# A four-layer network in one kernel: routing with stationary routers, and the work around the routing of two layers in joint blocks

## What was changed

**Routers as stationary operands.** The router, padded to 32 columns, is the stationary operand and a tile of 512 tokens the moving one. Four tiles write their logits to four partition quarters of one bank; ScalarE copies the bank out, and four transposes turn it so that tokens lie on partitions again.

**Routing and dispatch in one part.** `route` now also turns the tokens (TensorE, copied out by ScalarE), ten tiles before the first count and six behind it, and GpSimd scatters all tokens of the first choice as soon as their rows stand (`placed`), then those of the second. In layer 1 this part joins the block of tables, norm and mixer; the tables wait for `routed`, when rows and token copies are all there.

**Layer 2.** The norm's block also loads the weights of the scan, the routing and the experts. The next block holds centring, projection, routing, scatters, and then the scan's norm and weight products. The experts' hidden values, the collected rows and `ln2m` use the token buffer as their place, since the first residual buffer already holds the scan's input.

**Zeros.** `x_slots` is filled with zeros once, in eight stores between the fetches of layer 0, and no longer before each routing.

The core of the diff (padding of the routers by the host, and edits that only follow from these, are left out):

```diff
@@ -291,6 +294,11 @@
                 if i >= 2:
                     sp.wait_ge(gated, i - 1)
                 sp.dma_start(xt[:, i % 2], x_in[:, tile(i)]).then_inc(x_ready[i % 2], 16)
+                if i == 2:
+                    sp.wait_ge(zeroed, 1)
+                if 2 <= i < 2 + CLEARS:
+                    sp.dma_start(rows_out[i - 2], zeros[:].unsqueeze(1).broadcast_to([P, 4, TILE])).then_inc(cleared, 16)
+            sp.wait_ge(cleared, CLEARS * 16)
 
...
+            G.memset(zeros[:], 0.0).then_inc(zeroed, 1)
             squares(0)
...
         @block.scalar
         def _(act):
+            act.wait_ge(*after)
             nc.scalar.activation(mag[:], w["log_decay"], ACT.Sigmoid).then_inc(mag_ready, 1)
...
-def route(nc, tag, w, router, x_in, topk, capacity, slots, x_slots, weight=None):
+def route(nc, tag, w, router, x_in, tok, topk, capacity, slots, x_slots, counts, inside, weight=None, free=None, x_ready=None):
+
+    NG = NT // 4
+    R = 6
+    EARLY = 10
     with ExitStack() as ctx:
-        ps_l = ctx.enter_context(nc.psum_tensor(tag + "_psl", [P, NBLK, E8], F32))
-        ps_c = ctx.enter_context(nc.psum_tensor(tag + "_psc", [P, NBLK, E8], F32))
-        ps_t = ctx.enter_context(nc.psum_tensor(tag + "_pst", [P, NBLK, E8], F32))
+        ps = ctx.enter_context(nc.psum_tensor(tag + "_ps", [P, R, TILE], F32))
+        ps_l = ps[:, 2:6].rearrange("p g (b e) -> p (g b) e", e=32)[:, :, 0:E8]
+        ps_c, ps_t = (counts[:, n].rearrange("p (b e) -> p b e", e=E8) for n in range(2))
+        lgs = sb("lgs", [P, 2, TILE])
...
-            for b in range(NBLK):
-                last = nc.tensor.matmul(ps_l[:, b], x_in[:, b * P:(b + 1) * P], router, start=True, stop=True)
-            last.then_inc(logits, 1)
-            for k in range(topk):
+
+            def turn_logits(g):
+                pe.wait_ge(moved, g + 1)
+                at = ps[:, 2 + g].rearrange("p (j c e) -> p j c e", j=4, e=32)
+                for c in range(4):
+                    mm = nc.tensor.transpose(at[:, :, c], lgs[:, g % 2, c * P:(c + 1) * P], w["eye"])
+                mm.then_inc(logits_turned, 1)
+
+            def turn_tokens(t):
+                if t < 2:
+                    pe.wait_ge(moved, NG)
+                elif t < R:
+                    pe.wait_ge(exp_in, 1)
+                else:
+                    pe.wait_ge(copied, t - R + 1)
+                for s in range(4):
+                    b = t * 4 + s
+                    mm = nc.tensor.transpose(ps[:, t % R, s * P:(s + 1) * P], x_in[:, b * P:(b + 1) * P], w["eye"])
+                mm.then_inc(turned, 1)
+
+            def count(k):
                 pe.wait_ge(mask_ready, k + 1)
                 flat = mask[:].rearrange("p b e -> p (b e)")
-                nc.tensor.matmul(ps_c[:].rearrange("p b e -> p (b e)"), w["tri"], flat, start=True, stop=True)
-                nc.tensor.matmul(ps_t[:].rearrange("p b e -> p (b e)"), w["ones"], flat, start=True, stop=True)\
-                    .then_inc(counted, 1)
-
-        zeros = sb("zeros", [P, 16 * P])
+                nc.tensor.matmul(counts[:, 0], w["tri"], flat, start=True, stop=True)
+                nc.tensor.matmul(counts[:, 1], w["ones"], flat, start=True, stop=True).then_inc(counted, 1)
+
+            if free is not None:
+                pe.wait_ge(*free)
+            for g in range(NG):
+                for j in range(4):
+                    if x_ready is not None:
+                        pe.wait_ge(x_ready, g * 4 + j + 1)
+                    if g >= 2:
+                        pe.wait_ge(moved, g - 1)
+                    mm = nc.tensor.matmul(ps[j * 32:(j + 1) * 32, g % 2], router, x_in[:, tile(g * 4 + j)], start=True, stop=True)
+                mm.then_inc(logits, 1)
+                if g:
+                    turn_logits(g - 1)
+            turn_logits(NG - 1)
+            for t in range(EARLY):
+                turn_tokens(t)
+            count(0)
+            for t in range(EARLY, NT):
+                turn_tokens(t)
+            for k in range(1, topk):
+                count(k)
...
+        @block.scalar
+        def _(act):
+            for g in range(NG):
+                act.wait_ge(logits, g + 1)
+                if g >= 2:
+                    act.wait_ge(logits_turned, g - 1)
+                nc.scalar.copy(lgs[:, g % 2], ps[:, g % 2]).then_inc(moved, 1)
+            act.wait_ge(exp_in, 1)
+            nc.scalar.activation(sc[:], t1[:], ACT.Exp).then_inc(exp_done, 1)
+            for t in range(NT):
+                act.wait_ge(turned, t + 1)
+                nc.scalar.copy(tok[:, t * 4:t * 4 + 4], ps[:, t % R].rearrange("p (b c) -> p b c", c=P)).then_inc(copied, 1)
 
         @block.gpsimd
         def _(pool):
-            nc.gpsimd.memset(zeros[:], 0.0).then_inc(zeroed, 1)
-
-        @block.sync
-        def _(sp):
-            sp.wait_ge(zeroed, 1)
-            out = x_slots.rearrange("(i p s) c -> p i (s c)", p=P, s=16)
-            for i in range(n_slots // (16 * P)):
-                sp.dma_start(out[:, i], zeros[:]).then_inc(filled, 16)
-            sp.wait_ge(filled, n_slots // (16 * P) * 16)
-
-        @block.scalar
-        def _(act):
-            act.wait_ge(exp_in, 1)
-            nc.scalar.activation(sc[:], t1[:], ACT.Exp).then_inc(exp_done, 1)
+            for k in range(topk):
+                pool.wait_ge(placed, k + 1)
+                for b in range(NBLK):
+                    if k == 0:
+                        pool.wait_ge(copied, b // 4 + 1)
+                    at = slots[:, k * NBLK + b:k * NBLK + b + 1]
+                    nc.gpsimd.indirect_dma_start(x_slots, bass.IndirectOffsetOnAxis(ap=at, axis=0), tok[:, b], None,
+                                                 bounds_check=last_slot, oob_is_err=False).then_inc(sent, 16)
+            pool.wait_ge(sent, topk * NBLK * 16)
...
+                dve.sem_inc(placed, 1)
...
+            dve.wait_ge(copied, NT)
+            dve.sem_inc(routed, 1)
+        return routed, 1
...
-            route(nc, "r1", w, w["router"], xn, 2, N // E8, slots, x_slots, weight)
-                copied = dispatch(nc, "ds1", w, xn, rows_of(x), slots, x_slots, stage)
-                ready = eigen_tables(nc, w, *tables, stage, copied)
+                with nc.psum_tensor("r1_counts", [P, 2, TILE], F32) as counts:
+                    routed = route(nc, "r1", w, w["router"], xn, rows_of(x), 2, N // E8, slots, x_slots, counts, stage, weight=weight)
+                ready = eigen_tables(nc, w, *tables, stage, routed)
...
-            with pe.Fori(0, NT // U) as i:
-                for j in range(U):
-                    pe.wait_ge(done, i * U + j + 1)
-                    nc.tensor.matmul(ps[:, j], w["W_proj"], xn[:, tile(i * U + j)], start=True, stop=True).then_inc(ready, 1)
+            for t in range(NT):
+                if t >= 2:
+                    pe.wait_ge(done, t - 1)
...
-    layernorm(nc, "ln2", x, xn, w0, keep=x_d)
-    with ExitStack() as ctx:
-        w = ctx.enter_context(weights(nc, groups, "route", w0))
-        w = ctx.enter_context(weights(nc, groups, "experts2", w))
-        b1c = ctx.enter_context(nc.sbuf_tensor("l2_b1c", [P, E8 * 4], F32))
-        slots = ctx.enter_context(nc.sbuf_tensor("l2_slots", [P, NBLK], mybir.dt.uint32))
-        tok = ctx.enter_context(nc.sbuf_tensor("l2_tok", [P, NBLK, P], F32))
-        w2 = w["w2"].rearrange("p (m c) -> p m c", c=P)
-        centre_experts(nc, w, w["w1"], b1c)
-        project_tokens(nc, w, xn, x)
-        route(nc, "r2", w, w["W_gate"], x, 1, 2 * N // E8, slots, x_slots)
-        dispatch(nc, "ds2", w, x, tok, slots, x_slots)
-        experts_norm(nc, w, w["w1"], b1c, w2, x_slots, y_slots, x)
-        collect(nc, w, y_slots, slots, tok, x)
-        layernorm(nc, "ln2m", x, x, w, w["moe_g"], w["moe_b"])
-        load(nc, "g_kept", [(g_d, x)])
-    with weights(nc, groups, "mamba2", w0) as w:
-        layernorm(nc, "ln2a", xn, padded_tile(r0), w, w["ln1_g"], w["ln1_b"])
+    with ExitStack() as scan:
+        parts = scan_parts(nc, scan, False)
         with ExitStack() as ctx:
-            parts = scan_parts(nc, ctx, False)
-            mamba_weights(nc, w, groups["once2"][0], r0, parts)
-            mamba(nc, w, parts, False, r0, xn, xn, bc_d)
+            with joint(nc) as stage:
+                w = scan.enter_context(weights(nc, groups, "mamba2", w0, stage))
+                we = ctx.enter_context(weights(nc, groups, "route", w0, stage))
+                we = ctx.enter_context(weights(nc, groups, "experts2", we, stage))
+                layernorm(nc, "ln2", x, xn, w0, keep=x_d, inside=stage)
+            b1c = ctx.enter_context(nc.sbuf_tensor("l2_b1c", [P, E8 * 4], F32))
+            mean = ctx.enter_context(nc.sbuf_tensor("l2_mean", [P, 2, E8], F32))
+            slots = ctx.enter_context(nc.sbuf_tensor("l2_slots", [P, NBLK], mybir.dt.uint32))
+            tok = ctx.enter_context(nc.sbuf_tensor("l2_tok", [P, NBLK, P], F32))
```

(17 more changed lines are left out.)

131 lines of the change are left out of this document (59 added, 72 removed).

## The program it belongs to

```
logits = x @ router                       # 8192 x 8
p      = softmax(logits)
for k in range(topk):
    e    = argmax(p)                      # ties: the lowest expert
    rank = position of the token among those that chose e
    row  = e * topk * capacity + k * capacity + rank   # beyond capacity: dropped
    x_slots[row] = x                      # a scatter
```

## The kernel as it stood

| | us |
|---|---|
| median of 3 runs | 5388.18 |
| lowest and highest | 5381.73, 5389.06 |
| profiled execution | 5370.82 |
| its span, first to last instruction | 5369.2 |
| busy: TensorE, VectorE, ScalarE, GpSimd | 3905.4, 3699.0, 2520.4, 2821.4 |

### Its profile

How to read it: one execution, slowest core, us unless ns; L and a number is a source line. 1 busy time by engine, 2 the same in 40 slices (tenths; PEclk the granted TensorE clock), 3 DMA queues, 4 the chain that set the end, 5 groups by cost and what they waited for, 6 DMA issues and landing times. The chain is left out here.

```text
span 5369.2 us, 48185 instructions
## 1 busy us (share of the span) xinstructions
PE 3905.4 (73%) x13409; PEld 1816.7 (34%) x13472; DVE 3699.0 (69%) x5358; ACT 2520.4 (47%) x3866; POOL 2821.4 (53%) x2138
## 2 busy tenths in 40 slices
PE   4444466999529935888788778998958877777776
PEld 1111232764315622333333244554323322222222
DVE  5999766125227625999999754544433499999999
ACT  3444321334208815666666334444326555555554
POOL 2666446017154451999999330110002288888887
PEclk7777667999659968999999888999978899989999
DMA  1000211212311112444444143231030244444443
GB/s 46 8 8 8 99 68 41 68 54 79 135 47 54 46 43 77 160 155 154 154 157 153 62 91 43 42 42 22 0 107 8 75 134 136 135 136 138 138 138 99
DMA packets 160162, 451.51 MB, mean 84 GB/s; under 512 B 28310, under 2 KB 51672, under 8 KB 156208
## 3 DMA queue, kind: packets, MB, share of 16 engines
q1 hardware_dynamic: 141168, 396.48, 23.8%
q0 software_dynamic: 18752, 52.26, 2.8%
HBM read 367.84 MB, written 81.26 MB: 84 GB/s over the span
## 5 line engine op out<-in xcount | busy, mean ns | idle before, releaser
L1557 ACT ACTIVATE mb_h<-m_dt,m_a_neg 128x512 f32<-128x512 f32 x1024 | 665.1, 682 | 722.2 <-DVE m_hc L1710 547.6
L1421 PE MATMUL mb_y<-m_hc,m_diag_y 128*128 128x512 f32 x1024 | 548.1, 670 | 270.4 <-POOL m_hc L1637 157.6
L1701 DVE TENSOR_TENSOR_SCAN mb_h<-mb_h,m_u 128x1024 f32<-128x1024 f32 x320 | 734.0, 2294 | 10.4
L1658 POOL TENSOR_TENSOR m_u<-m_bsb,m_dtx 128x1024 f32<-128x1024 f32 x256 | 596.0, 2358 | 20.8 <-DVE mb_h L1701 13.9
L1421 PE MATMUL mb_y<-m_hc,w_common 128*128 128x512 f32 x1024 | 491.7, 619 | 150.3 <-DVE m_hc L1710 88.5
L1658 POOL TENSOR_TENSOR m_u<-m_bsb,m_xs 128x1024 f32<-128x1024 f32 x256 | 597.8, 2355 | 0.0
L1637 POOL TENSOR_TENSOR m_hc<-m_hs,m_csb 128x1024 f32<-128x1024 f32 x192 | 451.7, 2353 | 155.9 <-DVE m_hs L1701 154.3
L1701 DVE TENSOR_TENSOR_SCAN m_hs<-mb_h,m_u 128x1024 f32<-128x1024 f32 x192 | 437.5, 2279 | 0.2 <-POOL m_u L1658 0.2
L1421 PEld LDWEIGHTS mb_y<-m_hc,m_diag_y 128*128 128x128 f32 x1024 | 196.4, 207 | 616.1 <-POOL m_hc L1637 224.9
L2174 DVE TENSOR_REDUCE at_mx<-at_ps_s 128x4 f32<-128x512 f32 (+1 forms) x256 | 242.7, 957 | 221.1 <-PE at_ps_s L1988 221.0
L1710 DVE TENSOR_TENSOR m_hc<-mb_h,m_csb 128x1024 f32<-128x1024 f32 x320 | 391.7, 1224 | 4.6 <-issue 0.4
(11 more groups left out here) (491 smaller groups left out, 8373.2 us busy)
## 6 DMA issues: line engine op xcount, KB each, us to landing
m_bsb<-bc_rows SPq DMA_DIRECT2D x256, 512.0 KB, 5.0
m_csb<-bc_rows SPq DMA_DIRECT2D x256, 512.0 KB, 4.0
at_q<-q_parts SPq DMA_DIRECT2D x144, 128.0 KB
kept_x<-r SPq DMA_DIRECT2D x2, 4096.0 KB, 12.4
x_slots<-r1zeros SPq DMA_DIRECT2D x8, 1024.0 KB, 10.8
xg_xg<-x_slots SPq DMA_DIRECT2D x32, 256.0 KB, 2.7
y_slots<-xg_yo POOLq DMA_DIRECT2D x32, 256.0 KB, 2.3
x_slots<-r2zeros SPq DMA_DIRECT2D x8, 1024.0 KB, 10.0
```

The lines of the kernel that those rows point to most:

```text
L1421: mm = nc.tensor.matmul(ps_y[:, h], weight, hc[:, q % RING, s], start=False, stop=g == GROUPS - 1 and s == SG - 1)
L1557: ins = nc.scalar.activation(ps_h[:, q % 2, s], dt[:, i % 2, h], ACT.Exp, scale=a_neg[:, n:n + 1])
L1658: nc.gpsimd.tensor_tensor(u[:, q % RING], bsb[:, n % RING], dtx[:, i % 2, h].unsqueeze(1).broadcast_to([P, SG, TILE]), ALU.mult).then_inc( ...
L1701: V.tensor_tensor_scan(flat(to), flat(ps_h[:, q % 2]), flat(u[:, q % RING]), 0.0, ALU.mult, ALU.add).then_inc(h_ready, 1)
```

## Expected

No single engine bounds the four changed places; each is a string of stages, paced by the wait that ends last. Gains of 30.6 + 51.2 + 50.6 = 132.4 us from the 5388.2 median gave 5255.8 us, range 5231 to 5276.

## Timing with the edit

Faster: a run takes 2.7% less time than it did.

| compared on one chip | before, median of runs | after, median of runs | ratio, 95% interval | gain |
|---|---|---|---|---|
| first | 5386.78 (4 runs) | 5237.53 (4) | 0.9725 [0.9708, 0.9742] | 149.3 us |
| second | 5373.64 (9) | 5248.07 (5) | 0.9767 [0.9754, 0.9781] | 125.6 us |
| third | 5374.88 (9) | 5245.71 (5) | 0.9747 [0.9721, 0.9772] | 129.2 us |

The forecast was 5255.8 and a gain of 132.4. Each ratio is the middle of its interval, not the quotient of the two medians. The profiled execution of after took 5232.52 (span 5230.9), 138.3 us under the profiled execution of before.

A forecast was written before the change was run, and what follows sets the result against it.

The forecast's parts named there:

- layer 1, logits: Layer 1 routing: logits with the router stationary take 10.0 us in place of 27.48, gain 17.5 us (14.5 to 19.8).
- layer 1, transposes: Layer 1: token transposes run while VectorE chooses, so the mixer's tables no longer wait for them; gain 12.1 us.
- layer 1, counts: Layer 1 choices: counts may run at TensorE's upper clock, shortening VectorE's waits; gain 1.0 us (0 to 3.8).
- projection: Layer 2 projection: two banks instead of four, 0.94 us a tile against 0.86; loss 1.2 us (0 to 11).
- layer 2, logits: Layer 2 routing: first two sets run under the projection's last eviction, 6.7 us in place of 27.48; gain 20.8 us.
- choice, hand-over: Layer 2 before the scatters: one count shortened by 1.0 us; slots to first scatter only a hand-over, gain 2.8 us.
- scan's load, norm, weights: After layer 2's experts: scan's weight load, norm and weight products move to earlier cover; gain 50.6 us (50 to 51).
- Slowed scatters: Rival, chance 0.10: layer 2's scatters slow beside the scan's norm, costing 7 to 26 us (5263 to 5282).
- The loads did not outlast the norm: Rival, chance 0.05: layer 2's three loads end after the norm beside them, costing up to 5 us (5261).
- TensorE's clock did not stay low: Rival, chance 0.09: layer 2's projection and logits run at the lower clock, losing 18 us (5274).
- Layer 1's scatters: Rival, chance 0.03: they end after the mixer, leaving a gain of 48 us (5340); some 17 us are the margin.
- The zero stores: Rival, chance 0.01: stores moved to layer 0 hold up its x tiles, making the kernel slower than before (5560).

The follow-up runs named there:

- e2: Changed kernel with the tokens again as stationary operands of the routers, 64 matmuls of eight columns per layer: 5280.0 us, ratio to before 0.9824.
- e4: Changed kernel with the token transposes behind the last count again, evicted by VectorE behind its choices: 5247.9 us, ratio to before 0.9778.
- e3: Changed kernel with layer 2's router and expert weights loaded in two stages of their own behind the norm: 5251.65 us, ratio to before 0.9764.
- e5: Changed kernel with layer 2's projection waiting for the end of centring again: 5244.7 us, ratio to before 0.9754.
- e1: Changed kernel with the scan's norm and weights behind the gate's store again, in a stage of their own: 5284.4 us, ratio to before 0.9821.
- p1: Changed kernel with extra unread VectorE work (16 tensor_scalar, 12 additions, 9 scans) beside layer 2's scatters: 5239.16 us.

## Afterwards

### Why the prediction was right, point by point

| term | forecast | trace of after | undone |
|---|---|---|---|
| layer 1, logits | 17.5 | 27.48 - 8.12 = 19.4 | 19.4 (e2) |
| layer 1, transposes | 12.1 | 12.69 - 0.13 = 12.6 | 9.7 (e4) |
| layer 1, counts | 1.0 | 0.2 net | |
| layer 2, loads | 17.3 | 18.16 - 0.81 = 17.4 | 18.2 (e3) |
| centring | 10.5 | 11.13 - 0.42 = 10.7 | 10.0 (e5) |
| projection | -1.2 | 17.40 - 18.85 = -1.5 | |
| layer 2, logits | 20.8 | 27.48 - 5.69 = 21.8 | 17.5 (e2) |
| choice, hand-over | 1.0 + 2.8 | 0.9 + 2.7 | 0.9 (e4, hand-over) |
| scan's load, norm, weights | 50.6 | 62.50 - 11.92 = 50.6 | 41.8 (e1, without the loads) |
| sum | 132.4 | 134.8 | |

The middles of these two traces differ by 137.0; the 2.2 besides the terms lie elsewhere in the middle.

The bound was read rightly: each place was a string of stages, and what was put beside something longer cost nothing. Three covers were shown by taking them away (e1, e3, e5), and the order in which things end came as forecast.

*Off in size.* The logits were put at 10.0 us and 6.7, and took 8.12 and 5.69: the first two sets took 3.56 us and everything behind them ran at the upper clock (1.07 a set, 0.66 a turn), where I had charged a turn at the lower; and the last turn's end reached VectorE after 0.04 us (672.41 to 672.45), where I had put 0.4. The counts in layer 1: the first wait fell by 0.93, but the second choice now runs beside the first scatters, and its small VectorE operations grew (0.43 to 0.57 and 0.20 to 0.45 us in two of them), which took 0.4 back; the pauses of 0.14 us ahead of the two copies at L1002, where VectorE now signals `placed`, took another 0.2 (0.03 each before). This return I had not seen. Two figures of the working do not come out of its rows as written: the 13.0 for logits at the lower clock, nearer 13.7 with every set at 1.94 and every turn at twice 0.60, and the projection's loss, 13 x 0.08 = 1.0 and not 1.2. Neither moves the forecast by more than 0.2.

*The base.* The largest miss is not in the sum. I added 17.4 us to the profiled execution to reach the median of three runs, 5388.2. The later medians of before are 13 to 15 lower; from 5374.9 the same sum gives 5242.5, and 5245.7 was measured beside it. The first comparison's 149.3 has that high median in it; the middle's 136.6 is the better measure, and the sum is 4.2 short of it.

*The rivals.* Slowed scatters were to cost 7 to 26 us; the scatters' stretch grew by 0.3 (81.26 against 80.95 between first and last start). By the rule of the Trainium skill that I weighed ("SBUF — State Buffer", "Who interferes with whom": a tensor_scalar in a two-port mode and GpSimd lock each other out) it would have been 15 if the scatters were the ones to wait; the trace has VectorE's instruction stretched instead (0.54 to 0.77), and p1's scatters at 1.04 at most but once. The loads did not outlast the norm. TensorE's clock did not stay low: it was 0.50 in the projection's first 5.5 us, 0.98 in the rest (1380.50 to 1393.80) and 1.00 over the logits. Layer 1's scatters kept 17.0 us of room, their last landing counted as in the forecast's some 17. The zero stores cost nothing visible: routing in layer 1 began at 664.33, 661.06 and 665.85 in the three traces of after, at 661.38 and 665.69 in the two of before.

*Not tried:* the projection with four banks, so that its 1.5 us are read and not tested; and the zero stores were not moved by themselves.
